# Scores of two chunks at once in the halves of four PSUM banks, in a fused attention and mixture-of-experts layer

### What is the reference?

```
x = x + layernorm(attention(layernorm(x)))       # x: 2 x 2048 x 512, f32
x = x + layernorm(moe(layernorm(x)))

attention: q = x @ Wq + bq (16 heads of 32), k, v = x @ Wkv + bkv (4 heads of 32), rotary on q and k
  for each window of 128 queries: keys are the 16 first positions and those up to 127 back
  scores = q @ k.T / sqrt(32), masked; y = softmax(scores) @ v;   out = y @ Wo + bo
moe: top 2 of 8 experts, softmax weights scaled to sum 1
  expert = gelu(x @ wd.T + bd) * weight @ wu.T + bu; plus one shared unit of the same shape (512 -> 128 -> 512)
```

### What does the change do?

The first tile (chunks 0 to 3) stays. From chunk 4 on, the scores of an even chunk c and of c + 1 are issued together: the even one in columns 0 to 207 of the four banks, the odd one in columns 208 to 415. They signal once per bank and pair. VectorE takes the maxima of an odd chunk only once the exponential of the even chunk has read the same bank. The query projections 4 to 7, their emptying, swapping and rotating are made in pairs; the high and low parts of an output product come together; values precede the transposes of the inverses; and what is emptied between the chunks is put in another order.

```diff
--- before.py
+++ after.py
@@ -69,8 +69,8 @@
 SPLIT_ORDER = [K_PART, *range(Q_PART, PARTS), V_PART]
 CHUNKS = TILES * REP
 SLOTS = range(CHUNKS)
-OUT_HIGH, OUT_LOW = [6, 11, 14], [7, 12, 15]
-EMPTIED_AMID = [4, 12]
+OUT_AT = [7, 11, 14]
+PAIRED_FROM = REP
 
 
 EARLY = [("x_halo", (P, E)), ("x0", (P, E)), ("ident", (P, P)), ("x_meta", (META, E)), ("w_k", (P, KC, P)), ("x1", (P, E)), ("b_col", (P, 2, PARTS)),
@@ -117,13 +117,12 @@
             3: [("vm", 0), ("vr", 0)],
             4: [("xT", 4), ("xT", 5)],
             5: [("k", 2)],
-            6: [("q", 4), ("out", 0)],
-            7: [("q", 5)],
-            8: [("q", 6)],
-            9: [("q", 7)],
+            6: [("q", 4), ("q", 5)],
+            7: [("out", 0)],
+            8: [("q", 6), ("q", 7)],
             10: [("vT", 1)],
-            11: [("out", 1), ("x2T", 0)],
-            12: [("vm", 1), ("vr", 1)],
+            11: [("out", 1), ("vm", 1), ("vr", 1)],
+            12: [("x2T", 0)],
             14: [("out", 2)],
             15: [("x2T", 1)]}
     rotation = []
@@ -317,6 +316,15 @@
 
         x_halo, x_own = x_all[:, 0, :], x_all[:, 1:, :]
 
+        def score_columns(c):
+
+            at = WINDOW if c >= PAIRED_FROM and c % 2 else 0
+            return slice(at, at + WINDOW)
+
+        def scores_done(c, g):
+
+            return (c if c < PAIRED_FROM else PAIRED_FROM + (c - PAIRED_FROM) // 2) * KV + g + 1
+
         def x_rows(n):
             return x_halo if n == HALO else x_meta[:, :] if n == META_SET else x_own[:, SET_OF.index(n), :]
 
@@ -501,17 +509,19 @@
                     pe.wait_ge(q_roped, group * REP + r)
                 else:
                     pe.wait_ge(q_second_roped, 1)
+                paired = c >= PAIRED_FROM
                 for g in range(KV):
-                    if c and g % 2 == 0:
+                    if c and g % 2 == 0 and not (paired and c % 2):
                         pe.wait_ge(exp_done, (c - 1) * KV + g + 2)
                     head = slice(g * HD, (g + 1) * HD)
                     for h in range(2):
                         b = 2 * t + h
                         at = b % 4 * HALF
-                        last = nc.tensor.matmul(s_bank[g][h * HALF:(h + 1) * HALF, 0:WINDOW], qT[head, r, group, at:at + HALF],
+                        last = nc.tensor.matmul(s_bank[g][h * HALF:(h + 1) * HALF, score_columns(c)], qT[head, r, group, at:at + HALF],
                                                 kT[head, WINDOW_AT[b]:WINDOW_AT[b] + WINDOW], start=True, stop=True,
                                                 tile_position=(g * HD, h * HALF))
-                    last.then_inc(s_full, 1)
+                    if not paired or c % 2:
+                        last.then_inc(s_full, 1)
 
             def p_transposes(c):
                 pe.wait_ge(exp_done, (c + 1) * KV)
@@ -591,16 +601,16 @@
             queries(1)
 
             for c in SLOTS:
-                scores(c)
+                if c < PAIRED_FROM:
+                    scores(c)
+                elif c % 2 == 0:
+                    scores(c)
+                    scores(c + 1)
                 if c % REP == 1 and c > REP:
+                    values(c // REP - 1)
                     inverse_transposes(c // REP - 1)
-                    values(c // REP - 1)
                 if c:
                     p_transposes(c - 1)
-                if c == 7:
-                    queries(5)
-                if c in OUT_LOW:
-                    out_low(OUT_LOW.index(c))
                 if c == 0:
                     keys(1)
                 if c < 2:
@@ -614,16 +624,18 @@
                     x_transposes(5)
                 if c == 5:
                     keys(2)
-                if c in (6, 8, 9):
+                if c in (6, 8):
                     queries(c - 2)
+                    queries(c - 1)
                 if c == 10:
                     value_rows(1)
-                if c in OUT_HIGH:
-                    out_high(OUT_HIGH.index(c))
+                if c in OUT_AT:
+                    out_high(OUT_AT.index(c))
+                    out_low(OUT_AT.index(c))
                 if c == 11:
+                    value_transposes(1)
+                if c == 12:
                     x2_transposes(0)
-                if c == 12:
-                    value_transposes(1)
 
             def logits(j):
                 wait_emptied(pe, ("x2T", j))
@@ -811,7 +823,7 @@
                     act.wait_ge(inv_ready, t - 1)
                 for g in heads:
                     act.wait_ge(max_ready, c * KV + g + 1)
-                    nc.scalar.activation(probs[:, c % 2, g, :], s_bank[g][:, 0:WINDOW], ACT.Exp, bias=neg_max[:, c % 2, g:g + 1], scale=-1.0,
+                    nc.scalar.activation(probs[:, c % 2, g, :], s_bank[g][:, score_columns(c)], ACT.Exp, bias=neg_max[:, c % 2, g:g + 1], scale=-1.0,
                                          accum_out=row_sum[:, t % 2, r * KV + g:r * KV + g + 1]).then_inc(exp_done, 1)
 
             def empty_p(c):
@@ -890,32 +902,36 @@
                     xT_high(5)
                 if c == 6:
                     empty_keys()
-                if c in (7, 8, 9, 10):
+                if c in (7, 9):
                     empty_queries(c - 3)
                 if c == 11:
                     empty_value_rows(1)
-                if c == 13:
+                if c == 12:
                     empty_values(1)
-                if c in (6, 10):
+                if c in (6, 10, 14):
                     y_high(c // REP - 1)
+                if c >= PAIRED_FROM and c % 2 == 0:
+                    empty_p(c - 1)
+                exps(c, range(KV // 2))
+                if c in (5, 13):
+                    empty_inverses(c // REP - 1)
+                if c == 9:
+                    empty_queries(7)
+                exps(c, range(KV // 2, KV))
+                if c == 9:
+                    empty_inverses(1)
+                if c and c % REP == 0:
+                    widen_inverses(c // REP - 1)
+                if c and (c < PAIRED_FROM or c % 2):
+                    empty_p(c - 1)
+                if c == 7:
+                    empty_queries(5)
                 if c == 12:
                     x2_high(0)
-                exps(c, range(KV // 2))
-                if c % REP == 1 and c > REP:
-                    empty_inverses(c // REP - 1)
-                if c in EMPTIED_AMID:
-                    empty_p(c - 1)
-                exps(c, range(KV // 2, KV))
-                if c and c % REP == 0:
-                    widen_inverses(c // REP - 1)
-                if c and c not in EMPTIED_AMID:
-                    empty_p(c - 1)
                 if c in (2, 4):
                     wo_high(c // 4)
                 if c == 1:
                     empty_second_queries()
-                if c == 13:
-                    y_high(2)
                 for e in DOWN_SLOTS.get(c, []):
                     down_high(e)
                 if c == 7:
@@ -1084,19 +1100,18 @@
                     normalise_in(5)
                 if c == 3:
                     copy_meta()
-                if c == 4:
-                    wo_low(0)
-                if c == 5:
-                    wo_low(1)
+                if c in (4, 5):
+                    wo_low(c - 4)
                 if c == 6:
+                    rope_keys()
                     y_low(0)
-                    rope_keys()
-                if c in (7, 8, 9, 10):
+                if c in (7, 9):
                     rope_queries(c - 3)
+                    rope_queries(c - 2)
+                if c in (9, 13):
+                    rsqrt(var_attn, c // 4 - 1, "attn", rs_attn)
                 if c in (10, 14):
                     y_low(c // REP - 1)
-                if c in (9, 13):
-                    rsqrt(var_attn, c // 4 - 1, "attn", rs_attn)
                 if c == 10:
                     rsqrt(var_x1, 1, "x1", rs_x1)
                 if c == 14:
@@ -1230,8 +1245,10 @@
                 if c == REP:
                     dve.wait_ge(ld_mask[1], 16)
                 for g in heads:
-                    dve.wait_ge(s_full, c * KV + g + 1)
-                    nc.vector.tensor_tensor_reduce(out=s_bank[g][:, 0:WINDOW], in0=s_bank[g][:, 0:WINDOW], in1=mask_sb[:, c // REP, :],
+                    dve.wait_ge(s_full, scores_done(c, g))
+                    if c >= PAIRED_FROM and c % 2:
+                        dve.wait_ge(exp_done, (c - 1) * KV + g + 1)
+                    nc.vector.tensor_tensor_reduce(out=s_bank[g][:, score_columns(c)], in0=s_bank[g][:, score_columns(c)], in1=mask_sb[:, c // REP, :],
                                                    scale=-SCALE, scalar=3e38, op0=ALU.add, op1=ALU.min,
                                                    accum_out=neg_max[:, c % 2, g:g + 1]).then_inc(max_ready, 1)
 
@@ -1364,19 +1381,20 @@
             rope_first_queries()
 
             for c in SLOTS:
-                if c == 13:
-                    empty_values(1)
+                if c in (4, 12):
```

(27 more changed lines are left out.)

### What does the profiler show before the change?

One profiled execution on the slowest core, in us unless ns is written; L12 is line 12 of the kernel. 1 busy time (PEld: TensorE's weight loads), 2 busy tenths in 40 slices (PEclk: granted clock), 3 DMA queues, 4 the chain that ended last, 5 costly groups with the idle time before them and its releaser, 6 DMA issues.

```text
span 150.1 us, 3214 instructions; the slowest of 8 cores (149.0 to 150.1 us)
## 1 busy us (share of the span) xinstructions
PE 137.9 (92%) x1147; PEld 111.2 (74%) x1147; DVE 108.1 (72%) x332; ACT 90.2 (60%) x239; POOL 72.6 (48%) x82
## 2 busy tenths in 40 slices
PE   6987799996999989999998999999999999999960
PEld 4656688873787757877676679999988888887840
DVE  1675879985765585989899679628958354868783
ACT  3067468999793786878988372046776426473221
POOL 0255986999767553920194175320583032460221
PEclk9999999999999999999999999999999999999998
DMA  5899965600000000079800000130005100000034
GB/s 145 176 270 336 327 213 160 259 7 0 4 0 0 0 7 0 2 223 261 349 16 0 0 4 0 70 87 4 2 4 158 52 4 0 0 0 0 0 137 143
DMA packets 5487, 12.84 MB, mean 86 GB/s; under 512 B 1096, under 2 KB 2376, under 8 KB 5088
## 3 DMA queue, kind: packets, MB, share of 16 engines
q1 hardware_dynamic: 5328, 12.32, 26.8%
q0 software_dynamic: 144, 0.33, 0.8%
HBM read 11.58 MB, written 1.06 MB: 84 GB/s over the span
## 4 chain that ended last, share of the span: by engine, by line
PE 70%; DVE 8%; POOL 8%; ACT 6%; DMA 3%; issue 2%; DVEq 0%; SPq 0%; POOLq 0%
PE s_bank L656 12%; PE t_bank L684 11%; PE t_bank L656 6%; PE y_bank L549 5%; PE y_bank L684 4%; PE s_bank L511 4%; PE t_bank L520 4%; DMA x_all<-early 3%; POOL xn L1044 3%; PE t_bank L455 3%; PE t_bank L524 3%; PE t_bank L458 3%; PE t_bank L463 3%; PE y_bank L559 2%; DVE s_bank L1234 2%
## 5 line engine op out<-in xcount | busy, mean ns | idle before, releaser
L814 ACT ACTIVATE probs<-s_bank,neg_max 128x208 f32<-128x208 f32 x64 | 27.6, 450 | 8.8 <-DVE neg_max L1234 8.3
L1234 DVE CUSTOM_DVE_ANT_0 s_bank<-s_bank,mask_sb 128x208 f32<-128x208 f32 x64 | 22.4, 403 | 10.7 <-PE s_bank L511 10.6
L1122 POOL TENSOR_TENSOR wu_lo<-wu_raw,wu_hi 128x512 fp32r<-128x512 f32 x8 | 10.7, 1348 | 23.8 <-ACT wu_hi L760 15.4
L814 ACT ACTIVATION_READ_ACCUMULATOR probs<-s_bank,neg_max 128x1 f32 x64 | 14.1, 220 | 0.0
L656 PE MATMUL s_bank<-x2T_hi,wd_hi 128*128 128x256 f32 (+1 forms) x36 | 11.9, 331 | 0.0
L656 PE MATMUL s_bank<-x2T_lo,wd_hi 128*128 128x256 f32 (+1 forms) x36 | 11.5, 319 | 0.0
L656 PE MATMUL s_bank<-x2T_hi,wd_lo 128*128 128x256 f32 (+1 forms) x36 | 11.4, 318 | 0.0
L511 PE MATMUL s_bank<-kT,qT 32*64 32x208 f32 x256 | 10.5, 359 | 1.0 <-issue 0.8
L1225 DVE COPY pT_rest<-t_bank 80x512 f32<-80x512 f32 x16 | 10.8, 674 | 0.7 <-PE t_bank L524 0.7
L684 PE MATMUL t_bank<-wu_hi,h_hi 128*128 128x512 f32 x27 | 10.6, 394 | 0.2 <-DVE h_lo L1444 0.2
L1444 DVE TENSOR_TENSOR h_lo<-h_sb,h_hi 128x512 fp32r<-128x512 f32 x8 | 6.0, 756 | 6.7 <-ACT h_hi L760 6.6
(11 more groups left out here) (220 smaller groups left out, 404.1 us busy)
## 6 DMA issues: line engine op xcount, KB each, us to landing
wu_raw<-wu SPq DMA_DIRECT2D x1, 2304.0 KB, 13.7
w_raw<-early SPq DMA_DIRECT2D x6, 256.0 KB, 6.6
wd_raw<-wd SPq DMA_DIRECT2D x1, 1536.0 KB, 7.7
wo_raw_sb<-early SPq DMA_DIRECT2D x1, 1024.0 KB, 10.5
x_all<-early SPq DMA_DIRECT2D x3, 256.0 KB, 4.6
wd_raw<-wd SPq DMA_DIRECT2D x1, 768.0 KB, 6.0
comb_wide<-comb_rows_dram SPq DMA_DIRECT2D x3, 256.0 KB, 4.0
out_rows<-x_all SPq DMA_DIRECT2D x3, 256.0 KB, 2.0
```

Of the source, the lines that this page charges most:

```text
L814: nc.scalar.activation(probs[:, c % 2, g, :], s_bank[g][:, 0:WINDOW], ACT.Exp, bias=neg_max[:, c % 2, g:g + 1], scale=-1.0, accum_out=row_ ...
L1122: nc.gpsimd.tensor_tensor(wu_lo[:, e % BUFS, :], wu_raw[:, e, :], wu_hi[:, e % BUFS, :].bitcast(F32), ALU.subtract).then_inc(wu_lo_ready, 1)
L1234: nc.vector.tensor_tensor_reduce(out=s_bank[g][:, 0:WINDOW], in0=s_bank[g][:, 0:WINDOW], in1=mask_sb[:, c // REP, :], scale=-SCALE, scalar ...
```

### How fast was the old version?

| | |
|---|---|
| median of 3 runs | 152.5 us (151.82 to 152.56) |
| profiled execution | 151.92 us, span of the slowest core 150.1 us |
| spans of the 8 cores | 149.0 to 150.1 us, granted clock 0.991 to 1.0 |
| busy | PE 137.9 us (92%), PEld 111.2, DVE 108.1 (72%), ACT 90.2 (60%), POOL 72.6 (48%) |
| chain that ended last | PE 70%, DVE 8%, POOL 8%, ACT 6%, DMA 3%, issue 2% |
| TensorE, chunk of scores / its transposes | 0.54 us / 1.03 us |
| TensorE, one projection of queries | 1.4 us |
| TensorE, value products of a tile / output product of a tile | 1.87 us / 2.8 us |
| start of the scores of chunks 5, 6, 8, 10, 12, 14, 15 | 36.0, 41.5, 50.3, 59.4, 66.6, 74.2, 77.6 us |

### What happened to the run time?

New time over old: 1.0196, so slower.

The changed kernel takes 155.2 us (median, 155.15 to 155.31) against 152.16 us before (152.5 was the median of three runs that the forecast started from); the ratio is 1.0196, with a 95% interval of 1.0164 to 1.0229. Slower by 3.0 us, outside the range of the forecast.

The account below looks back on a forecast made before the run. TensorE was taken to set the pace, with only its idle time to win. Gains of 1.8 us and losses of 2.1 us summed to +0.3 us on 152.5 us: predicted 152.8 us, range 151.0 to 154.7.

Parts of the forecast that it names:

- 0.8 us of stall there: Chunks 12 and 13: only 6.1 us of TensorE work to hide the later exponentials, so a loss of 0.8 us.
- The gain of 0.72 us: TensorE's idle ahead of the transposes of the second tile's normalised rows: forecast to go, as the output product finishes earlier.
- The idle ahead of the inverses (0.52 us): TensorE's idle ahead of the transposes of the inverses: values issued ahead of them were to hide 0.52 us.
- Query 7: GpSimd's rotations made in pairs: query 7 forecast 0.4 us late, part of the 1.0 us lost to late queries.
- the transposes of chunk 10: Chunk 10, behind ScalarE's later exponentials: a stall of 0.3 us on TensorE was counted.
- The exponentials of chunk 12: Start of a pair: ScalarE's copy of transposed probabilities goes first, so exponentials begin at about 2.3 us.
- chunk 5's scores: Moved ahead of the transposes that wait for GpSimd, into the 1.34 us of TensorE idle: a gain of 0.54 us.
- query 5: GpSimd's paired rotations: ready near 51.0 us against a need at 50.4, part of the 1.0 us for late queries.
- ScalarE's late start at the pairs: ScalarE empties transposed probabilities before a pair's exponentials: stalls of 0.8 us in chunks 12 and 13, 0.3 us at chunk 10.
- the forecast's worst case: ScalarE's late start and late queries cost 0.8 us in each pair from chunk 8, 0.72 us stays: about 154.6 us.

### Why was the prediction wrong?

The forecast was 152.8 us, near no change; the kernel took 155.2 us against 152.16 before, 3.0 us slower.

**The main cause.** TensorE uses three PSUM banks in rotation. The change moved the transposes of the first tile's normalised rows behind the scores of chunks 12 and 13, so that their bank comes due again at chunk 12's second transposes. VectorE frees it with a subtraction that the new order puts behind the scaled values of the third tile, which wait for ScalarE. TensorE stood idle for 1.63 us behind it on all eight cores. Moving that one subtraction ahead brought the time from 155.2 to 152.75 us, 2.45 of the 3.0 us, with the pairing and all the rest as changed.

**What it was worth, in two parts.** On each core the way from the first tile's transposes to the second's got 1.32 us shorter with the subtraction moved. The rest is TensorE's clock. In all four executions of the changed kernel one or two cores had a mean granted clock of 0.979 or 0.980; in the traced one it was at the 1.2 GHz level for over 3 us right behind the wait. When the changed kernel was run again, the execution without such a core took 154.03 us and the others 155.1 to 155.3, so the clock cost the device time about 1.2 us. On the three slow cores that were traced, in two executions, the way between the two tiles' transposes was 15.07 to 15.09 us, on the other thirteen 13.75 to 13.77. With the subtraction moved no core was below 0.990 in ten executions. The Trainium skill, on the page "TensorE: Matmul & The Clock Gate", section "What's actually happening", says that the array's clock is gated by how busy TensorE has recently been; by that page the trace agrees, the fall coming after idle, though the other seven cores stood idle in the same places and kept their clock. What brings a core down stays open. Filling 1.3 us of the 1.63 us with repeated transposes did not prevent slow cores (155.59 us), and with both waits in place but ScalarE's order changed in chunks 6, 10 and 14 no core fell below 0.986 in four executions (154.32 us).

**The step that failed: the path through chunks 12 to 15.** The forecast followed scores, ScalarE's copies and exponentials, and GpSimd's query rotations. It had no term, and gave no reason for having none, for when a bank of the rotation comes free or for VectorE's copies. It expected 0.8 us of stall there, behind the exponentials. Instead came 1.06 us for VectorE's copy of chunk 11's second transposes, behind a copy, an addition, four maxima and a reciprocal, and then the 1.63 us. ScalarE's chain was only next in line: with the bank put right, the scores of chunks 14 and 15 waited for the exponentials of chunk 13 (1.65 us from first to last in place of 0.96). With the copy moved up between the maxima as well, the first idle fell to 0.39 us and the time to 152.52 us, the same as before the change (ratio 1.0008, 0.9992 to 1.0024).

**The gain of 0.72 us that didn't come.** The wait for the second tile's normalised rows was to vanish, since the output product is finished earlier. It grew to 1.31 us, and with the bank and the copy put right it was still 1.11 us. The late bank explains only these 0.2 us: TensorE does not wait for the output product there but for VectorE, which takes 5.9 us from the first maximum of chunk 14 to those rows, before and after the change. The maxima begin 0.96 us behind the start of their scores in place of 0.71, as they are signalled by the pair, and TensorE is through with its own work in 5.6 us in place of 6.0. An output product finished earlier only lengthens that wait.

**What held.** The idle ahead of the inverses (0.52 us) is gone. Query 7 came late, 0.56 us against 0.4 forecast, and the transposes of chunk 10 waited 0.40 us against 0.3. The exponentials of chunk 12 began 2.1 us after the scores of its pair, 2.3 forecast. Two terms were too large: chunk 5's scores moved into the wait for GpSimd took 0.3 us off it and not 0.54, and query 5, forecast 0.6 us late, showed as 0.3 us (the scores of chunks 8 and 9 took 1.28 us in place of 0.96). Up to the first tile's transposes the gains and losses nearly cancelled, as summed: 3.76 us later with some 3.8 us more work ahead of them. With the bank and the copy put right, the 152.52 us lie within the forecast's range, but in part by luck, as the gain of 0.72 us is missing there too.

**Pairing was not the loss.** With the new order kept but each chunk's scores issued alone the kernel took 155.45 us, with the same 1.63 us of waiting. Within that order pairing even gained about 1 us: the median core took 152.95 us without it and 151.85 with it, and the executions without a slow core 155.17 and 154.03 us (one execution of each). ScalarE's late start at the pairs, a part of the forecast's worst case, was not it either where it was taken away: with the exponentials first in chunks 6, 10 and 14 the wait ahead of chunk 10's transposes stayed at 0.41 us and the way between the tiles' transposes at 13.76 us, against 13.75. For chunk 12 no run takes it away.

### What carries over to other kernels?

When a kernel hands a few banks round in rotation, moving one use changes which later use meets its bank: list for every use in the new order who frees the bank it takes, and what stands ahead of that instruction on its engine, before summing the time. A freeing copy or subtraction belongs ahead of anything on its engine that waits for a third engine. A wait of one to two microseconds on TensorE may cost more than its length, as on eight cores one that drops its clock sets the time.

### What did the runs show of the hardware?

On core 2 of the changed kernel the granted clock was 0.87 from 75 to 76 us and 0.50 from 76 to 79. TensorE had been busy for 2.96 us of the 4 from 70 to 74 and had stood idle from about 69.8 to 70.9 and from 73.8 to 75.5; it was working again in nearly all of the low stretch. Core 0, with the same two waits, kept 1.00. Which core falls changes from one execution to the next (core 2, core 0, core 3, then cores 5 and 6 in the four), so one traced core says little about it. The kernel before isn't free of it: in one of its 26 executions beside the experiments a core had a mean of 0.981.

Score matmuls of 0.96 us for two chunks took 1.69 us on the core at the lower level, and the transposes behind them 1.11 us in place of 0.66.

Two chunks in the halves of a bank give no overlap of engines in that bank here: the kernel makes VectorE wait until the exponential of the even chunk has read the bank. The Trainium skill, page "PSUM — Partial Sum Buffer", section "PSUM bank collisions raise a hardware error", has the rule behind this, to guard by bank and quadrant and not by address; no run here shows a collision.
